# Two attentions on eight cores: score and maximum matmuls read all 128 rows, with zeros under the queries' terms

## What was changed

The buffers keep 128 partitions. Matmuls of scores and maxima now read all of them: the rows under the last term hold zeros on the queries' side, and ones on the keys' side in the first attention; the second attention's keys have what is left there against zeros of the queries. The queries' buffers are cleared by VectorE and GpSimd; the second attention's queries of the second half move to a buffer of their own. As the late block's maximum matmul now also reads the row with the negative early maximum, it gives the late maximum less the early one, and VectorE adds them. The scheduler's items, two waits of a GpSimd sum and its table of weights are changed too, and so is the order of the items.

```diff
-ONES = [("ones", c) for c in range(2)]
+ONES = [("ones", c) for c in range(2)] + [("clear",)]
...
             if (c, w) == (0, "q"):
-                out["S"] += [(i, "P") for i in [ROTS[-1]] + values(0) + values(1)]
+                out["S"].append((("clear",), "G"))
...
+        if k == "unit1" and item[2] >= 2:
+            out["G"].append((item[:2] + (item[2] - 1, item[3]), "G"))
...
-            out["P"].append((UNITS[first_unit(n + 1) - 1], "G"))
+            out["P"] += [(UNITS[first_unit(n + 1) - 2 + h], "G") for h in range(2)]
...
 PULL = {
-    ...
+    ...
 }
-SLACK, RESERVED = 1.5, 1
+SLACK, RESERVED = 1.12, 1
...
-        qs = [qs0[:, 0:6 * HALF], steps[:, H2 * HALF:H2 * HALF + HALF + QUARTER]]
+        qs = [qs0[:, 0:6 * HALF], sb("qs1", [P, HALF + QUARTER], F32R)[:]]
...
                     mm(d, kx[:, 0, key], q[:, 0, m0:], start=True, stop=False)
-                    last = mm(d, kx[0:D1 + 1, 1, key], q[0:D1 + 1, 1, m0:], start=False, stop=True)
+                    last = mm(d, kx[:, 1, key], q[:, 1, m0:], start=False, stop=True)
...
-                    last = mm(s[:, to:to + n], ks[kh][0:TERMS + 1, h, key * P:(key + 1) * P],
-                              qs[a][0:TERMS + 1, q0:q0 + n], start=True, stop=True, skip_group_check=True)
+                    last = mm(s[:, to:to + n], ks[kh][:, h, key * P:(key + 1) * P], qs[a][:, q0:q0 + n],
+                              start=True, stop=True, skip_group_check=True)
...
-                    last = mm(m[:, :], qs[a][0:TERMS, strip * P:(strip + 1) * P], ks[b][0:TERMS, head2(a, strip), :],
+                    last = mm(m[:, :], qs[a][:, strip * P:(strip + 1) * P], ks[b][:, head2(a, strip), :],
                               start=True, stop=True)
...
+            def clear():
+                pool.wait_ge(m_ready, max(after("m_ready", i) for i in [ROTS[-1]] + values(0) + values(1)))
+                nc.gpsimd.memset(qs[0].bitcast(F32), 0.0).then_inc(cleared, 1)
...
+            pool.wait_ge(const_done, CONSTS - 2)
+            ms(k0[D1:, :, 1, :].bitcast(F32), 1.0).then_inc(const_done, 1)
             pool.wait_ge(const_done, CONSTS - 1)
-            ms(k0[D1:D1 + 1, :, 1, :].bitcast(F32), 1.0).then_inc(const_done, 1)
+            ms(qs[1][TERMS:].bitcast(F32), 0.0).then_inc(const_done, 1)
...
-                    last = V.tensor_tensor(run2[:, a, at], mx2[:, a, 0, at].bitcast(F32), mx2[:, a, 1, at].bitcast(F32),
-                                           ALU.max)
+                    early, late = (mx2[:, a, kh, at].bitcast(F32) for kh in range(2))
+                    if a:
+                        last = V.tensor_tensor(run2[:, a, at], early, late, ALU.max)
+                    else:
+                        last = V.scalar_tensor_tensor(out=run2[:, a, at], in0=late, scalar=0.0, in1=early, op0=ALU.max,
+                                                      op1=ALU.add)
...
-            V.memset(k1[D1:D1 + 1, :, :, 1, :].bitcast(F32), 1.0).then_inc(ones_set, 1)
+            V.memset(qq[D1:, :, :, 1, :].bitcast(F32), 0.0).then_inc(ones_set, 1)
+            V.memset(k1[D1:, :, :, 1, :].bitcast(F32), 1.0).then_inc(ones_set, 1)
```

More of the change, by code:

```diff
@@ L234 @@
     "aoT": (0.5, 0.62), "resid": (0.2, 1.9, 0.8), "fproj": (0.8, 0.9), "add": (0.72,), "store": (1.16,),
-    "masks": (0.48,), "consts": (1.5,), "ones": (0.2,),
+    "masks": (0.48,), "consts": (1.5,), "ones": (0.2,), "clear": (2.7,),
 }
@@ L413, in needs @@
         out["V"].append((("consts",), "G"))
+    if k == "clear":
+        out["G"] += [(i, "P") for i in [ROTS[-1]] + values(0) + values(1)]
     if k == "consts":
@@ L531, in increments @@
         out["pow_done"] = 1
+    if k == "clear":
+        out["cleared"] = 1
     if k == "resid":
@@ L541 @@
 PULL = {
-    "V 0": 47.5, "V 1": 2.2, "V 2": 80.3, "V 3": -24.0, "V 4": -19.9, "V 6": 4.7, "V 7": -6.9, "add 0": -1.1,
-    "add 1": 11.7, "aoT": 0.5, "consts": -65.6, "fproj 0": 3.9, "fproj 1": 3.0, "masks": 81.8, "max1 0": -72.7,
[23 rows of a table removed]
+    "V 0": 9.3, "V 1": -55.5, "V 2": -9.4, "V 3": 78.1, "V 4": -34.3, "V 5": 21.7, "V 6": -6.8, "add 0": -4.9,
+    "add 1": -6.1, "aoT": 24.6, "clear": 10.0, "consts": 15.3, "fproj 0": 1.0, "fproj 1": 0.6, "masks": -87.7,
[24 rows of a table added]
 }
-SLACK, RESERVED = 1.5, 1
+SLACK, RESERVED = 1.12, 1
 def takes_bank(item):
@@ L577 @@
 SEMS = ("s_ready", "exp_done", "sum_done", "pv_done", "m_ready", "evac_done", "vec_done", "rope_done", "link",
-        "pow_done", "added")
-RAISED_BY = dict(zip(SEMS, "PAGPPAVGVGG"))
+        "pow_done", "added", "cleared")
+RAISED_BY = dict(zip(SEMS, "PAGPPAVGVGGG"))
 AFTER = {}
@@ L692, in routed_kernel @@
         sems = {n: semaphore(n) for n in SEMS}
-        s_ready, exp_done, sum_done, pv_done, m_ready, evac_done, vec_done, rope_done, link, pow_done, added = (
+        s_ready, exp_done, sum_done, pv_done, m_ready, evac_done, vec_done, rope_done, link, pow_done, added, cleared = (
             sems[n] for n in SEMS)
@@ L712, in routed_kernel @@
         STACKED1, MAXROW1, MAXROW2 = 16 * 4, 16 * 2, 16
-        WEIGHTS, CONSTS = 16, 5
+        WEIGHTS, CONSTS = 16, 6
         def bank_of(item):
@@ L799, in stack2 @@
                 if (c, w) == (0, "q"):
-                    sp.wait_ge(m_ready, max(after("m_ready", i) for i in [ROTS[-1]] + values(0) + values(1)))
+                    sp.wait_ge(cleared, 1)
                 else:
@@ L821, in _ @@
                     n = item[1]
+                    sp.wait_ge(ones_set, 1)
                     sp.wait_ge(evac_done, after("evac_done", item))
@@ L876, in unit1 @@
                     pe.wait_ge(const_done, CONSTS)
-                    pe.wait_ge(ones_set, 1)
+                    pe.wait_ge(ones_set, 2)
                 q = qq[:, n % NQ, h]
@@ L994, in job @@
                     n = item[1]
-                    pe.wait_ge(sum_done, after("sum_done", UNITS1[first_unit(n + 1) - 1]))
+                    pe.wait_ge(sum_done, max(after("sum_done", UNITS1[first_unit(n + 1) - 2 + h]) for h in range(2)))
                     for h in range(2):
@@ L1319, in _ @@
                     resid(item)
+                elif item[0] == "clear":
+                    clear()
         @block.vector
```

## The computation

```python
x = x + layernorm(attn(layernorm(x)))      # 8 heads of 64, rotary positions, causal
x = x + layernorm(ffn(layernorm(x)))       # 8 heads of 16, no mask

def attn(x):
    q, k, v = (split_heads(x @ W.T) for W in (Wq, Wk, Wv))       # 8 x 1024 x 64
    q, k = rope(q), rope(k)
    scores = where(causal, (q @ k.T) / sqrt(64), -inf)
    return merge_heads(softmax(scores) @ v) @ Wo.T

def ffn(x):                                 # four groups of 256 tokens
    # group e uses only the first 128 / 2**e features of its tokens, in q, k, v and in the output
    q, k, v = (linear(norm(x), w[:, :m], b) for w, b in ...)     # 8 heads of 16
    out = softmax(q @ k.T * 128 ** -0.5) @ v
    return concat(out[..., :m] @ o_w[:m, :m].T + o_b[:m], padded) + x
```

## Where the time went without the edit

| | us |
|---|---|
| median of 2 runs | 387.54 (383.34 and 391.74) |
| profiled execution: time | 381.98 |
| profiled execution: span of the slowest core | 380.4 |
| profiled execution: spans of all cores | 369.2 to 380.4 |
| TensorE matmuls busy | 335.3 (88%) |
| VectorE, ScalarE, GpSimd busy | 181.2, 122.4, 120.0 (48%, 32%, 32%) |
| TensorE in the chain that ended last | 74% |
| mean granted clock, cores 0 to 3 and 4 to 7 | 0.795 and 0.783 |

### Its profile

How to read it: one execution, slowest core, us unless ns; L and a number is a source line. 1 busy time by engine, 2 the same in 40 slices (tenths; PEclk the granted TensorE clock), 3 DMA queues, 4 the chain that set the end, 5 groups by cost and what they waited for, 6 DMA issues and landing times.

```text
span 380.4 us, 6062 instructions; the slowest of 8 cores (369.2 to 380.4 us)
## 1 busy us (share of the span) xinstructions
PE 335.3 (88%) x1594; PEld 201.5 (53%) x1594; DVE 181.2 (48%) x388; ACT 122.4 (32%) x235; POOL 120.0 (32%) x144
## 2 busy tenths in 40 slices
PE   0577689999999999999987999999779979999980
PEld 0556567666767655755653454467336443334540
DVE  3665757535443562398553540343622484332044
ACT  1333123234121143323424343311674104334530
POOL 5133338255140187477403745720120000000011
PEclk9989889599655999988996998975985555555586
DMA  5928387333300003303424010000003200000002
GB/s 133 262 54 200 85 181 155 85 76 92 83 0 2 3 2 83 84 0 66 105 56 103 9 30 1 0 5 0 2 1 76 57 2 0 0 2 0 1 2 56
DMA packets 14611, 20.49 MB, mean 54 GB/s; under 512 B 3068, under 2 KB 6834, under 8 KB 14578
## 3 DMA queue, kind: packets, MB, share of 16 engines
q1 hardware_dynamic: 14578, 20.10, 22.8%
HBM read 3.81 MB, written 0.52 MB: 11 GB/s over the span
## 4 chain that ended last, share of the span: by engine, by line
PE 74%; DMA 7%; DVE 6%; SPq 5%; issue 3%; ACT 2%; POOL 1%; POOLq 0%; DVEq 0%; ACTq 0%
PE attn L901 11%; PE ring L1046 8%; PE ring L883 7%; PE ring L985 7%; PE ring L914 7%; PE attn L934 6%; PE ring L884 5%; PE ring L973 4%; PE ring L1011 4%; PE ring L999 4%; DMA steps<-hilo 3%; DMA mask<-mask_in_dram 3%; PE ring L1019 2%; PE ring L1029 2%; DMA k<-hilo 2%
## 5 line engine op out<-in xcount | busy, mean ns | idle before, releaser
L1115 ACT ACTIVATE probs<-ring 128x512 f32<-128x512 f32 (+1 forms) x140 | 77.4, 574 | 136.6 <-PE ring L886 59.8
L1259 POOL TENSOR_TENSOR probs<-probs 128x256 f32<-128x256 f32 (+2 forms) x64 | 58.4, 917 | 26.8 <-ACT probs L1115 22.4
L1467 DVE TENSOR_REDUCE mx<-ring 128x1 fp32r<-128x512 f32 x60 | 39.5, 687 | 46.3 <-PE ring L1046 46.2
L1422 DVE TENSOR_REDUCE mx<-ring 128x1 f32<-128x512 f32 x64 | 37.0, 586 | 31.8 <-PE ring L985 19.0
L1288 POOL TENSOR_TENSOR rstd<-var,neghalf 128x4 f32<-128x4 f32 (+1 forms) x8 | 9.8, 1227 | 122.7 <-DVE var L1358 122.7
L901 PE MATMUL attn<-probs,v 128*64 128x512 f32 (+3 forms) x192 | 44.8, 561 | 1.5 <-ACT probs L1115 1.5
L1272 POOL TENSOR_TENSOR rqk<-rtmp 128x256 f32<-128x256 f32 x32 | 24.5, 770 | 48.6 <-DVE rtmp L1400 41.2
L985 PE MATMUL ring<-k,steps 128*128 128x512 f32 (+2 forms) x64 | 31.1, 510 | 9.0 <-DMA steps<-hilo 5.8
L934 PE MATMUL attn<-probs,v 128*32 128x256 f32 (+1 forms) x176 | 27.5, 692 | 3.8 <-ACT probs L1115 2.5
L883 PE MATMUL ring<-steps,k 128*128 128x512 f32 (+2 forms) x64 | 30.6, 478 | 0.0
L1400 DVE TENSOR_TENSOR rtmp<-ring,rope 128x512 f32<-128x512 f32 x32 | 21.8, 687 | 16.6 <-PE ring L973 13.5
(11 more groups left out here) (133 smaller groups left out, 529.3 us busy)
## 6 DMA issues: line engine op xcount, KB each, us to landing
steps<-hilo SPq DMA_DIRECT2D x24, 256.0 KB, 3.9
steps<-hilo SPq DMA_DIRECT2D x24, 128.0 KB, 3.6
k<-hilo SPq DMA_DIRECT2D x8, 256.0 KB, 3.6
steps<-hilo SPq DMA_DIRECT2D x18, 64.0 KB, 2.0
rope<-rope_in_dram SPq DMA_DIRECT2D x2, 512.0 KB, 10.4
k<-hilo SPq DMA_DIRECT2D x8, 128.0 KB, 3.5
k<-hilo SPq DMA_DIRECT2D x16, 64.0 KB, 2.0
ot<-wqk_dram SPq DMA_DIRECT2D x1, 768.0 KB, 11.9
```

Of the source, the lines that this page charges most:

```text
L1115: nc.scalar.activation(probs[:, SLOT_OF[u], c0:c1], bank_of(item)[:, c0:c1], ACT.Exp, scale=SCALE1 if item[0] == "unit1" else SCALE2).then ...
L1259: add(a[:, q0:], a[:, q0:], probs[:, SLOT_OF[u], c0:c0 + HALF - q0], ALU.add).then_inc(sum_done, 1)
L1422: last = V.tensor_reduce(dst[:, HT * h + qb:HT * h + qb + 1], m[:, 0:w], AX_X, ALU.max)
L1467: last = V.tensor_reduce(mx2[:, a, b, strip:strip + 1], m[:, :], AX_X, ALU.max)
```

## Measured

The edit saved 11.0% of the run time.

| | before | after |
|---|---|---|
| median of all runs, us | 389.84 (383.34 to 392.92, 10 runs) | 343.11 (341.89 to 346.83, 11 runs) |
| ratio, 95% interval | | 0.8899 (0.885 to 0.8948) |
| profiled execution, us | 381.98 | 341.77 |
| span of the profiled slowest core, us | 380.4 | 340.2 |
| mean granted clock, cores 0 to 3, 4 to 7 | 0.795, 0.783 | 0.893, 0.894 |

The kernel became 11% faster: 343.11 / 0.8899 = 385.6 us before, so some 42.5 us less.

What follows compares the result with a forecast made beforehand. The prediction took TensorE to bound the kernel where the change acts, at a low clock. From the fast time of 383 us: 383 - 27 - 2 + 2 = 356 us, 342 to 376 us in 8 of 10 cases.

Steps and rivals of the forecast that it cites:

- the clock falls with rows and columns at work, not with idle time: TensorE's low stretches, 280 to 360 us and 100 to 122 us: granted clock 0.50 to 0.56 in the first, though fully busy.
- A matmul of more rows costs the same at a given clock: Score and maximum matmuls: reading 128 rows at the same columns costs the same, and no matmul is removed.
- 34 us are won: Second attention, 283 to 363 us: TensorE's 76 us of busy time become 42 us at clock 0.9 instead of 0.5.
- 7 us go to new waits: Second attention: 7 us allowed for new waits between maximum, row and scores, leaving 27 us of gain.
- others would then end last: 300 to 360 us: others than TensorE end last, with an exponential at 0.596 us and a maximum at 0.686 us.
- the dip at 100 us: First attention, 100 to 122 us: low clock while fully busy, led by 8-row and one-column matmuls; 2 us to gain.
- The wider memsets are small: VectorE's and GpSimd's 3,072 columns: about 2.6 us, while VectorE waits 3.25 us for x at the start anyway.
- the 2 us that the sum charges: The 2 us added in 383 - 27 - 2 + 2 = 356 us.
- The new order is worth a few us either way: Whole kernel: the changed order of the work gains or costs a few us.
- The strongest way to the other side: 32-column value matmuls or a load limit keep the clock low; clear and order cost a few us: 388 us; slower 0.05.
- the prediction's suspicion of the 8-row and one-column matmuls: First attention, 100 to 122 us: these matmuls lead the fully busy low-clock stretch, read as few rows and columns at work.

## Looking back

### Why the prediction was right, and which terms it mis-sized

The main cause: matmuls of 64 and 65 rows held TensorE's granted clock at 0.50, 1.2 GHz, though the engine was busy, and the same matmuls with 128 rows, the added ones zeros on one side, let it run at 2.4 GHz for most of the time: from 300 to 320 us it was 0.50 on all eight cores before and 1.00 on all eight after. With full rows in exactly the old order the kernel took 340.04 us (0.8976 of before); with 64 and 65 rows again in the new order 393.42 us, beside 389.5 us for before. The kernel went to 0.8899 of before, by about 42.5 us to 343.11 us. The forecast was 356 us, and the range of 342 to 376 us held the time, just.

Point by point:

- "TensorE bounds the kernel, and the clock falls with rows and columns at work, not with idle time." The rows' part is shown. With 64 and 65 rows in the second attention alone the engine was busy 20.00 of 20 us and its clock was 0.50; with 96 rows there the tail (from the second half's output projection to the end) was 96.4 us, between 91.3 with 128 and 119.9 with 64 and 65 (medians of the eight cores). The Trainium skill, "TensorE: Matmul & The Clock Gate", section "What's actually happening", has the gate set by how busy the engine has been. The busy time in the trace isn't the measure of it here, since 20.00 of 20 us went with 0.50; the measurement decides. That columns count, as the prediction also had it, was not tried.
- "A matmul of more rows costs the same at a given clock." Right: 0.40 us for 512 columns at the upper clock with 65 rows and with 128. The Trainium skill, "TensorE: Matmul & The Clock Gate", in the table of "Why this matters for your kernels", says that a single matmul of 32 rows takes as long as one of 128. The trace agrees for 65 rows.
- "Between 283 and 363 us 34 us are won, and 7 us go to new waits: 27 us." The sum is close, its terms less so. The tail went from 119.4 to 89.9 us on the profiled cores, 29.5 us, and from 117.9 to 91.3 in the median of eight, 26.6 us. On the profiled cores TensorE's busy time in the tail fell from 101.2 to 69.6 us, 31.6 us, and its idle time grew from 18.2 to 20.3 us, 2.1 us. So less was won by the clock, whose mean in the tail was 0.84 and not 0.9, and much less went to waits; that the two misses partly cancel is luck. That others would then end last in places came true. In the chain of waits from 280 to 330 us VectorE's maxima have 11.0%, where before they had 3.9% of 290 to 370 us, and eleven maximum matmuls from 285.9 us on take 6.12 us, with 0.43 or 0.44 us of issue at seven of them. Pieces of that chain after the change (start, us, what; "issue" is time in which TensorE waited for nothing that the profile shows):

```profile
286.15 0.48 PE ring L1055 x2
287.00 0.44 issue
...
291.63 0.46 DVE mx L1486
292.22 1.29 DVE mx L1486 x2
```

- "The first attention gains 2 us from the dip at 100 us." This is the step that failed, in size and in reason. The head, up to the second half's output projection, got 10.7 us shorter on the profiled cores and 13.5 us in the median of eight (256.3 to 242.8). The prediction put the dip down to the 8-row and one-column matmuls that lead that stretch and that the change leaves alone. They are still there, 32 of the 8-row ones from 100 to 140 us, and the clock is 0.91. With only the first attention's second score matmuls at 65 rows again the head was 253.1 us, 10.3 us longer: most of the head's gain comes from these. They stand in every unit of scores, together with full matmuls, and their cost is spread over the whole head, not in one dip. Some of the rest is the second attention's, since 22 of its 60 maximum matmuls run in the head: with that attention alone at 64 and 65 rows the head was 247.7 us.

- "The wider memsets are small, 2.6 us each, and hide at the start." The size was right: 2.62 us for VectorE's and 2.66 us for GpSimd's clear at 145.7 us, in the middle of the kernel. VectorE's hides but in part: its wait for the second half of x shrank from 3.25 to 1.37 us, and the first matmul starts at 13.17 us in place of 12.56, so 0.6 of the 2 us that the sum charges show at the start.

- "The new order is worth a few us either way." With the old order and full rows the ratio was 0.8976 (0.8911 to 0.9041), with the new one 0.8899 (0.885 to 0.8948). The intervals overlap, so with full rows no worth of it is shown. With 64 and 65 rows it was no help: that kernel took 390.74 to 394.88 us, beside 377.53 to 392.03 us for before.
- "The strongest way to the other side: value matmuls of 32 columns or a limit on load keep the clock low." It didn't come. These matmuls are unchanged, and the clock from 300 to 320 us was 1.00 on all eight cores. No limit on load shows there either, at TensorE busy 17.2 to 19.0 of 20 us.

What stays open: why the rows count, whether by themselves or together with the columns, whether those of the weights or those of the moving operand (every edit changed both), and how much of the mix may be narrow. Narrow score matmuls alone don't pull the clock down at once: before the change it was 1.00 from 270 to 280 us with 65-row matmuls among full-row value matmuls. Nor are full rows enough to hold it up. After the change the clock still falls in the head:

```profile
180.00:220.00 40.00, 39.84 (x155) 22.13 (x156) 17.99 (x30) 13.49 (x26) 14.41 (x14) 0.74 0.20 47
```

From 180 to 200 us it was 0.54 on this core and 0.54 to 0.74 on the eight, with TensorE busy 20.00 of 20 us here. Sixteen one-column matmuls stand just ahead and sixteen of 8 rows within; from 184 to 190 us every matmul read 128 rows, and the clock was 0.50. So the prediction's suspicion of the 8-row and one-column matmuls is wrong for 100 to 140 us, and untested for these 20 us.

### What to carry to other kernels

Where TensorE is busy nearly all the time and its granted clock still reads 0.5, look at how many rows its matmuls read before looking for waits. Filling the unused rows with zeros on one side costs no matmul time; here it took two clears of about 2.6 us, some wider memsets and a buffer, and gave 10 to 11%. All frequent matmuls of the stretch have to be filled: with the maxima left at 64 rows among them, the full ones ran slowly too (572 to 704 ns on the eight cores in place of 430 to 455). And a stretch whose mean clock is 0.85 also has time in it: the smaller, spread loss of the first attention was worth about 10 us.

### What the runs showed of the hardware

- Rows with zeros on one side counted for the clock: with 64 rows of terms and 64 more of zeros, or nearly so, it was 1.00 from 300 to 320 us on all eight cores, and with 64 or 65 rows of the same terms 0.50.
- After the second attention's projections the rows of the scores and maxima went with whether the clock came back, more than with whether it fell. Before the change it was 1.00 from 270 to 280 us, with 65-row score matmuls and value matmuls and with TensorE busy 7.4 of 10 us; it fell while projections of 32 and 16 rows ran, from 281 us on, and then stayed at 0.50 for some 80 us. No run changed these projections, so that they bring the fall is not shown. Stretches of before (columns as in the stretches further up):

```profile
276.00:280.00 4.00, 2.83 (x18) 1.42 (x18) 1.28 (x5) 2.66 (x7) 1.32 (x1) 1.00 0.00 0
280.00:284.00 4.00, 2.57 (x12) 0.87 (x12) 0.00 (x0) 3.61 (x8) 0.53 (x2) 0.80 0.01 2
284.00:290.00 6.00, 6.00 (x26) 3.90 (x23) 1.04 (x2) 2.33 (x4) 0.00 (x0) 0.50 0.28 65
```

After the change it fell at the same projections, at 270 us there, and was back at times from 278 us on:

```profile
262.00:270.00 8.00, 5.47 (x34) 2.74 (x26) 2.94 (x17) 6.40 (x14) 2.17 (x3) 1.00 0.00 0
270.00:278.00 8.00, 8.00 (x34) 4.18 (x33) 1.44 (x2) 4.44 (x8) 0.00 (x0) 0.57 0.22 51
278.00:286.00 8.00, 8.00 (x49) 3.96 (x48) 3.73 (x6) 4.01 (x8) 0.00 (x0) 0.79 0.35 82
```
